# GRU recurrence of a four-layer kernel: input share in blocks of 16 steps by 4 quarters, reset gate first, update gate's sigmoid in rows

**Profiler page.** How to read it: one execution, slowest core, us unless ns; L and a number is a source line. 1 busy time by engine, 2 the same in 40 slices (tenths; PEclk the granted TensorE clock), 3 DMA queues, 4 the chain that set the end, 5 groups by cost and what they waited for, 6 DMA issues and landing times.

```text
span 483.7 us, 18726 instructions; the slowest of 8 cores (473.2 to 483.7 us)
## 1 busy us (share of the span) xinstructions
PE 355.6 (74%) x8412; PEld 271.5 (56%) x8412; DVE 237.0 (49%) x991; ACT 150.8 (31%) x602; POOL 28.7 (6%) x42
## 2 busy tenths in 40 slices
PE   3055999777799999888887666666666666666664
PEld 2012434433679899787576555555555555555553
DVE  3464443654433334331455655555555555555554
ACT  1002235366323223412232332333323323323332
POOL 8200000000011001120000000000000000000000
PEclk9555557979999999998899999999999999999998
DMA  2423619996000000000000000000000000000000
GB/s 69 118 80 91 210 57 281 332 283 193 1 1 1 2 1 1 1 1 0 3 5 4 3 4 5 4 4 4 4 4 5 4 3 4 5 3 4 5 4 24
DMA packets 12294, 22.12 MB, mean 46 GB/s; under 512 B 2450, under 2 KB 9590, under 8 KB 11958
## 3 DMA queue, kind: packets, MB, share of 16 engines
q1 hardware_dynamic: 11904, 20.82, 14.0%
q10 hardware_dynamic: 310, 0.10, 0.1%
HBM read 19.43 MB, written 1.44 MB: 43 GB/s over the span
## 4 chain that ended last, share of the span: by engine, by line
DVE 19%; PE 19%; ACT 11%; issue 3%; DVEq 0%
PE ps L1739 18%; DVE work L1824 7%; ACT work L1788 5%; ACT work L1790 5%; DVE work L1833 5%; DVE work L1825 5%; DVE work L1827 2%; PE ps L1730 1%; PE ps L1779 0%; DVE gi L1809 0%; DVE work L1840 0%; PE ps L1736 0%; DVEq L1723 0%; DVE ps L1819 0%
## 5 line engine op out<-in xcount | busy, mean ns | idle before, releaser
L1739 PE MATMUL ps<-w_hh,work 128*2 128x128 f32 (+1 forms) x4096 | 108.0, 246 | 72.8 <-DVE work L1833 72.8
L1739 PEld LDWEIGHTS ps<-w_hh,work 128*2 128x2 f32 x4096 | 82.6, 85 | 98.1 <-DVE work L1833 96.5
L1739 PE MATMUL ps<-gi,ident 128*2 128x64 f32 (+1 forms) x3072 | 80.3, 237 | 0.8 <-DVE ps L1819 0.8
L1786 ACT ACTIVATE work<-work 128x4 f32<-128x4 f32 x128 | 26.5, 207 | 163.5 <-DVE work L1824 163.5
L1824 DVE STREAM_TRANSPOSE work<-ps 128x64 f32<-128x64 f32 x128 | 32.3, 252 | 68.2 <-PE ps L1739 68.0
L1739 PEld LDWEIGHTS ps<-gi,ident 128*2 128x2 f32 x3072 | 62.0, 85 | 2.4 <-DVE ps L1819 1.2
L1833 DVE TENSOR_TENSOR_SCAN work<-work 128x12 f32<-128x12 f32 x128 | 23.4, 183 | 35.2 <-ACT work L1790 35.2
L1822 DVE STREAM_TRANSPOSE work<-ps 128x64 f32<-128x64 f32 x128 | 35.9, 280 | 0.7 <-PE ps L1739 0.7
L1825 DVE STREAM_TRANSPOSE work<-ps 128x64 f32<-128x64 f32 x128 | 33.6, 262 | 0.0
L904 DVE TENSOR_REDUCE cols<-ps 128x2 f32<-128x512 f32 x32 | 21.2, 688 | 24.5 <-PE ps L401 24.0
L401 PE MATMUL ps<-ring 75*128 75x256 bf16 x64 | 18.5, 413 | 18.5 <-DMA ring<-k_scratch 17.2
(11 more groups left out here) (188 smaller groups left out, 417.1 us busy)
## 6 DMA issues: line engine op xcount, KB each, us to landing
big<-in_L_cond_qkv_w SPq DMA_DIRECT2D x1, 6144.0 KB, 24.4
ring<-in_L_cond_out_w SPq DMA_DIRECT2D x1, 2048.0 KB, 29.3
ring<-in_L_cond_ffn_w SPq DMA_DIRECT2D x2, 1024.0 KB, 23.0
cond_w<-in_L_cond_ada_w SPq DMA_DIRECT2D x1, 1536.0 KB, 6.9
ring<-q_scratch SPq DMA_DIRECT2D x4, 288.0 KB
ring<-k_scratch SPq DMA_DIRECT2D x4, 288.0 KB
k_scratch<-work SPq DMA_DIRECT2D x4, 192.0 KB, 6.3
w_qkv<-in_L_cond_W_qkv SPq DMA_DIRECT2D x1, 768.0 KB, 7.6
```

The costliest lines, as they stand in the source:

```text
L1739: return nc.tensor.matmul(m.ps[SLAB * j:SLAB * j + B, g + t % 2, 0:w.free_size()], state, w, tile_position=(0, SLAB * j), skip_group_check ...
L1786: nc.scalar.activation(rz.rearrange("p (c s) -> p c s", s=2)[:, :, 1], r_cols[:, 0:COLS], ACT.Sigmoid).then_inc(pair_s, 1)
```

**Old kernel.**

| | before |
|---|---|
| time, median of 3 (lowest to highest) | 485.9 us (485.22 to 486.24) |
| span of the profiled execution, slowest core | 483.7 us |
| other cores' spans, from | 473.2 us |
| PE busy | 355.6 us (74%), 8412 instructions |
| DVE busy | 237.0 us (49%), 991 instructions |
| ACT busy | 150.8 us (31%), 602 instructions |
| chain that ended last, by engine | DVE 19%, PE 19%, ACT 11%, issue 3% |
| first and last state scan start | 238.5 and 479.8 us |

**Reference program.**

```python
def _L3_cond_ref(initial_state, inputs, W_ih, W_hh, b_ih, b_hh):
    B, T, D = (16, 128, 256)
    def cell(h, x):
        gi = x @ W_ih + b_ih
        gh = h @ W_hh + b_hh
        i_r, i_z, i_n = jnp.split(gi, 3, axis=-1)
        h_r, h_z, h_n = jnp.split(gh, 3, axis=-1)
        r = jax.nn.sigmoid(i_r + h_r)
        z = jax.nn.sigmoid(i_z + h_z)
        n = jnp.tanh(i_n + r * h_n)
        h_new = (1.0 - z) * n + z * h
        return (h_new, h_new)
    xs = jnp.swapaxes(inputs, 0, 1)
    _, hs = jax.lax.scan(cell, initial_state, xs)
    return jnp.swapaxes(hs, 0, 1)
...
x = x + _L3_cond_ref(cond_2048, x, L3_cond_W_ih, L3_cond_W_hh, L3_cond_b_ih, L3_cond_b_hh)
```

**Patch.**

- The share of the input is kept in `gi` in 8 blocks of 16 steps. The partition of an element is 32 times its quarter plus twice the step plus the batch row, and the free axis holds the quarter's 64 units of four gates. Block 0 is computed ahead of step 0, block c+1 in steps 1 to 4 of block c, and its bias is added by VectorE in steps 6 and 7.
- It is copied to PSUM by three products a step, with 98 columns of the identity as stationary operand, instead of twelve on the narrow tiles. The wait for the update gate's transposition ahead of it goes. The input's share of the candidate lies beside the update gate, in the same bank.
- The recurrent products are in three groups, reset, hidden, update, each 64 columns wide, each with its own semaphore.
- The update gate's sigmoid runs on the rows in PSUM (64 columns), ahead of the transposition, which goes from SBUF to the places that the state scan reads. VectorE runs it behind the candidate's scan.
- The biases are loaded by quarter, and the transposed input is stored with the batch row innermost.

```diff
-HALVES = B
-STEPS = N // HALVES
 SLAB = 32
+STEPS = SLAB // B
+BLOCKS = N // STEPS
...
-        m.gi = sb("gi", [P, HALVES, 4 * D])
+        m.gi = sb("gi", [P, BLOCKS, 4 * UNITS])
...
-            pool.wait_ge(m.gru_loaded, 16 * 7)
-            nc.gpsimd.tensor_tensor(m.gi_bias[:, 0, 0:2 * D], m.gi_bias[:, 0, 0:2 * D], m.gi_bias[:, 1, 0:2 * D], ALU.add)
-            nc.gpsimd.tensor_copy(m.gi[:].rearrange("p h (j g f) -> p h j g f", j=QUADS, g=4)[:, :, :, 1],
-                                  m.gi_bias[:, 1, 2 * D:].rearrange("p (j f) -> p j f", j=QUADS).unsqueeze(1).broadcast_to([P, HALVES, QUADS, UNITS]))
+            pool.wait_ge(m.gru_loaded, 16 * GRU_LOADS)
+            nc.gpsimd.tensor_tensor(m.gi_bias[:, 0, 0:2 * UNITS], m.gi_bias[:, 0, 0:2 * UNITS], m.gi_bias[:, 1, 0:2 * UNITS], ALU.add)
+            nc.gpsimd.tensor_copy(m.gi[:].rearrange("p c (g f) -> p c g f", g=4)[:, :, 1],
+                                  m.gi_bias[:, 1, 2 * UNITS:].unsqueeze(1).broadcast_to([P, BLOCKS, UNITS]))
...
-        nc.scalar.activation(m.x3T[:].rearrange("p k (h b t) -> p b k h t", h=HALVES, b=B)[:, c],
-                             bank(s.X3B, 0, D).rearrange("p (k h t) -> p k h t", k=KT, h=HALVES), ACT.Copy).then_inc(s.x3T_s, 1)
+        nc.scalar.activation(m.x3T[:].rearrange("p k (t b) -> p b k t", b=B)[:, c],
+                             bank(s.X3B, 0, D).rearrange("p (k t) -> p k t", k=KT), ACT.Copy).then_inc(s.x3T_s, 1)
...
-    bih, bhh = a["L3_cond_b_ih"], a["L3_cond_b_hh"]
-    sp.dma_start(m.gi_bias[:, 0], bih.unsqueeze(0).broadcast_to([P, 3 * D])).then_inc(m.gru_loaded, 16)
-    sp.dma_start(m.gi_bias[:, 1], bhh.unsqueeze(0).broadcast_to([P, 3 * D])).then_inc(m.gru_loaded, 16)
+    for i, bias in enumerate((a["L3_cond_b_ih"], a["L3_cond_b_hh"])):
+        quads = bias.rearrange("(g j f) -> j g f", g=3, j=QUADS)
+        for j in range(QUADS):
+            sp.dma_start(m.gi_bias[SLAB * j:SLAB * (j + 1), i].rearrange("p (g f) -> p g f", g=3),
+                         quads[j].unsqueeze(0).broadcast_to([SLAB, 3, UNITS])).then_inc(m.gru_loaded, 16)
...
-    RH, Z, NI, GI, LATER = 0, 2, 4, 4, 6
-    GATES = ((0, 2 * D), (2 * D, 3 * D))
-    PIECES = 3 * D // P
-    piece = lambda i: m.ps[:, LATER + i // 4, i % 4 * P:(i % 4 + 1) * P]
+    names = ("gru_bias gru_block_ps gru_gi gru_zeroed gru_first gru_injected gru_r_ps gru_h_ps gru_z_ps gru_ni_turned "
+             "gru_r_turned gru_z_rows gru_n_and_z gru_r_and_hidden gru_npre gru_state gru_back_ps gru_summed gru_stored").split()
+    (bias_s, block_ps, gi_s, zeroed, set_s, injected, r_ps, h_ps, z_ps, ni_turned,
+     r_turned, z_rows_s, nz_s, pair_s, npre_s, state_s, back_ps, summed, stored) = [sem(x) for x in names]
+
+    R, HID, Z, GI = 0, 2, 4, 6
+    PARTS = (slice(0, UNITS), slice(UNITS, 3 * UNITS))
+    REACH = SLAB * (QUADS - 1) + B
     bank = lambda g, t: m.ps[:, g + t % 2, 0:UNITS]
-    hidden = lambda t: m.ps[:, RH + t % 2, UNITS:2 * UNITS]
+    added = lambda t: m.ps[:, Z + t % 2, UNITS:2 * UNITS]
...
     spread = lambda v: v.rearrange("p (c k) -> p k c", k=KT)
+    z_cols = z3.rearrange("p (c k s) -> p k c s", k=KT, s=3)[:, :, :, 2]
     half = lambda s: halves.rearrange("p (c k s) -> p k c s", k=KT, s=2)[:, :, :, s]
 
     w_quads = m.w_hh[:].rearrange("p k (g j f) -> p k j g f", g=3, j=QUADS)
-    w_rh, w_z = w_quads[:, :, :, 0:3:2], w_quads[:, :, :, 1]
+    w_r, w_z, w_h = w_quads[:, :, :, 0], w_quads[:, :, :, 1], w_quads[:, :, :, 2]
+    w_in = m.w_ih[:].rearrange("p k (g j f) -> p k j g f", g=3, j=QUADS)
...
         @block.tensor
         def _(pe):
-            pe.wait_ge(m.dma_w[1], 16)
-
-            for c, (lo, hi) in enumerate(GATES):
-                for k in range(KT):
-                    mm = nc.tensor.matmul(m.ps[:, GI + c, 0:hi - lo], x3T[:, k, 0], m.w_ih[:, k, lo:hi], start=(k == 0), stop=(k == KT - 1))
-                mm.then_inc(gi_ps, 1)
-
-            def later_share(i):
-
-                i, k = divmod(i, KT)
-                nc.tensor.matmul(piece(i), x3T[:, k, 1], m.w_ih[:, k, i * P:(i + 1) * P], start=(k == 0), stop=(k == KT - 1)).then_inc(later_ps, 1)
+            def block_share(c, part, k):
+
+                gates = (slice(0, 1), slice(1, 3))[part]
+                for j in range(QUADS):
+                    mm = nc.tensor.matmul(m.ps[SLAB * j:SLAB * (j + 1), GI + c % 2, PARTS[part]], m.x3T[:, k, SLAB * c:SLAB * (c + 1)],
+                                          w_in[:, k, j, gates], start=(k == 0), stop=(k == KT - 1),
+                                          tile_position=(0, SLAB * j), skip_group_check=True)
+                if k == KT - 1:
+                    mm.then_inc(block_ps, 1)
+
+            def inject(t):
+
+                c, at = divmod(t, STEPS)
+                if at == 0:
+                    pe.wait_ge(gi_s, 2 * (c + 1))
+                for g, f in ((R, slice(0, 1)), (HID, slice(1, 2)), (Z, slice(2, 4))):
+                    mm = nc.tensor.matmul(m.ps[0:REACH, g + t % 2, 0:gi[:, c, f].free_size()], m.ident[:, B * at:B * at + REACH],
+                                          gi[:, c, f], start=True, stop=False, skip_group_check=True)
+                mm.then_inc(injected, 1)
 
             def product(g, t, j, state, w, **flags):
                 return nc.tensor.matmul(m.ps[SLAB * j:SLAB * j + B, g + t % 2, 0:w.free_size()], state, w,
                                         tile_position=(0, SLAB * j), skip_group_check=True, **flags)
-
-            def inject(t):
-
-                h, at = divmod(t, STEPS)
-                if at == 0:
-                    pe.wait_ge(gi_s, 2 if h == 0 else 2 + PIECES)
-                if t >= 2:
-                    pe.wait_ge(z_turned, t - 1)
-                for g, f in ((RH, slice(0, 2)), (Z, 2), (NI, 3)):
-                    for j in range(QUADS):
-                        mm = product(g, t, j, m.ident[:, at::STEPS], gi[:, h, j, f], start=True, stop=(g == NI))
-                mm.then_inc(injected, 1)
 
             def gates(t):
                 if t > 0:
                     pe.wait_ge(state_s, t)
                 state = triple(t).rearrange("p (b k) s -> p k b s", k=KT)
-                for g, w_g, done in ((RH, w_rh, rn_ps), (Z, w_z, z_ps)):
+                for g, w_g, done in ((R, w_r, r_ps), (HID, w_h, h_ps), (Z, w_z, z_ps)):
+                    if g == Z:
+                        pe.wait_ge(ni_turned, t + 1)
                     for k in range(KT):
                         for j in range(QUADS):
                             mm = product(g, t, j, state[:, k, :, 1], w_g[:, k, j], start=False, stop=(k == KT - 1))
                     mm.then_inc(done, 1)
 
+            pe.wait_ge(m.dma_w[1], 16)
+            for part in range(2):
+                for k in range(KT):
+                    block_share(0, part, k)
             pe.wait_ge(zeroed, 1)
             pe.wait_ge(set_s, 1)
             inject(0)
             for t in range(N):
                 gates(t)
+                c, at = divmod(t, STEPS)
+                if c + 1 < BLOCKS and 1 <= at <= 4:
+                    block_share(c + 1, (at - 1) // KT, (at - 1) % KT)
                 if t + 1 < N:
                     inject(t + 1)
-                if t < KT * PIECES:
-                    later_share(t)
 
 
             pe.wait_ge(state_s, N)
             every = states.rearrange("p (t s) -> p t s", s=STRIDE)
             for b in range(B):
                 for k in range(KT):
-                    mm = nc.tensor.transpose(m.ps[:, RH + b, k * P:(k + 1) * P], every[:, 2:N + 2, 3 * (KT * b + k) + 1], m.ident[:])
+                    mm = nc.tensor.transpose(m.ps[:, R + b, k * P:(k + 1) * P], every[:, 2:N + 2, 3 * (KT * b + k) + 1], m.ident[:])
                 mm.then_inc(back_ps, 1)
 
         @block.scalar
@@ -1784,8 +1792,8 @@
             for t in range(N):
                 act.wait_ge(r_turned, t + 1)
                 nc.scalar.activation(rz.rearrange("p (c s) -> p c s", s=2)[:, :, 1], r_cols[:, 0:COLS], ACT.Sigmoid).then_inc(pair_s, 1)
-                act.wait_ge(z_turned, t + 1)
-                nc.scalar.activation(z3.rearrange("p (c s) -> p c s", s=3)[:, :, 2], z_cols[:, 0:COLS], ACT.Sigmoid).then_inc(nz_s, 1)
+                act.wait_ge(z_ps, t + 1)
+                nc.scalar.activation(z_rows, bank(Z, t), ACT.Sigmoid).then_inc(z_rows_s, 1)
                 act.wait_ge(npre_s, t + 1)
                 nc.scalar.activation(triple(t)[:, :, 0:3:2], npre.rearrange("p (c s) -> p c s", s=2)[:, :, 1:2].broadcast_to([P, COLS, 2]),
                                      ACT.Tanh).then_inc(nz_s, 1)
@@ -1797,48 +1805,43 @@
             v.memset(z3, 0.0).then_inc(bias_s, 1)
             v.memset(states[:, 0:2 * STRIDE], 0.0).then_inc(bias_s, 1)
             dve.wait_ge(bias_s, 2)
-            dve.wait_ge(m.gru_loaded, 16 * 7)
-            v.memset(z3.rearrange("p (c s) -> p c s", s=3)[:, :, 1], -1.0)
+            dve.wait_ge(m.gru_loaded, 16 * GRU_LOADS)
```

(74 more changed lines are left out.)

**Outcome.** New time over old: 0.9588, so faster.

| | before | after |
|---|---|---|
| time, median (lowest to highest) | 485.9 us (485.22 to 486.24) | 465.89 us (464.91 to 467.99) |
| span of the profiled execution, slowest core | 483.7 us | 466.3 us |
| first and last state scan start | 238.52 and 479.81 us | 238.40 and 462.41 us |
| usual step, scan to scan | 1.90 us | 1.74 us |
| PE, DVE, ACT busy | 355.6, 237.0, 150.8 us | 393.9, 279.8, 149.7 us |

The ratio after to before is 0.9588, 95% interval 0.9555 to 0.962: 20 us less. In some runs of any kernel the cores of a die show a lower granted clock and the time is longer (here 500.8 us for the kernel before, 489.5 with the sigmoid on columns, 530.66 and 545.51 with products added on one tile); medians and ratios leave these out.

What follows compares the result with a forecast made beforehand. The prediction took the latency of the recurrence's closed chain, 128 steps of 1.90 us, as the bound. Its terms, 22 + 3.5 - 5 = 20.5 us saved, gave 466 us, range 456 to 476 us.

Steps and rivals of the forecast that it cites:

- The chain: Recurrence: reset alone ends 0.22 us earlier, update sigmoid moves to rows; step 1.73 us, 0.17 shorter, 22 us in 128 steps.
- Injection and shares: Recurrence steps: six dense records fit; next block's share sticks out 0.15 us in 28 steps, 4 us back, VectorE's additions 1.
- Start: Ahead of step 0: the whole first half's input share no longer stands there; about 3.5 of 5.1 us go.
- The fear on record: TensorE becomes the limit if tile switches drain the array and dense records cost 0.19 us: step 1.95, 490 us; slower 0.08.

**Why the prediction was right, and where its terms were not.**

**Main cause.** The recurrence is 128 times one closed chain, and the changed kernel shortens it from 1.90 to 1.74 us: 127 steps between first and last state scan took 241.3 us before and 224.0 after. Time 465.89 us against 485.9, ratio 0.9588; predicted 466. With the reset gate first but the update gate's sigmoid on columns the kernel took 471.11 us (step 1.78); with the sigmoid on rows but the reset transposition waiting for the hidden products 486.6 (one run, step 1.91); with neither 486.01 (step 1.91). So, with the dense injection in place, reset-first brings 15 us by itself, and the sigmoid on rows 5 more, but only on top of it.

**The chain was right within 0.05 us at each point.** Forecast: the reset transposition starts 0.22 us earlier, because a gate's 64 columns cost 0.22 us of streaming; measured 0.21 (0.48 us behind the first product instead of 0.69). From the end of one state scan (420.70) the forecast had candidate's scan at 1.05, update products' end at 0.96, state scan at 1.54, step 1.73; measured 1.09, 0.91, 1.57 and 1.74. Some durations were off, in both senses: the hidden transposition took 0.30, not 0.26 us, and the update gate's 0.29, not 0.21; its sigmoid on rows took 0.22, not 0.27, and so all came out nearly level. VectorE, not ScalarE, now holds the chain, as forecast, by little: it has no pause from the reset transposition to the state scan, and tanh ends 0.02 us before its last transposition. The predicted 22 us (0.17 us a step) were 0.158 x 128 = 20.2.

**Injection and shares: the term was too large.** Forecast: six dense records fit, and the next block's share sticks out by 0.15 us in 28 steps, with VectorE's additions 5 us in all. The six loads took 0.59 us, not 0.73; two of the four steps with a share took about 1.76 us instead of 1.74, some 0.3 us in all, and the additions nothing measurable. In their place came stalls of TensorE's instructions, which the forecast did not have: up to 0.46 us in single steps, some 1.5 us on the profiled core, less on most others (first to last scan 222.4 to 224.0 us). Five of the eight stalled steps of the profiled core are the third or fifth of a block, in or directly behind a step whose share makes it 124 instructions instead of 108.

**Start: the term was too large as well.** Forecast -3.5 us; from the share's first product to the first state scan 7.40 us became 5.26, -2.1, and the first step gave 1.0 back (2.74 us). The granted clock was 0.50 there (the lower of the two levels, 1.2 GHz) after TensorE had been busy for only 1.1 of the 3 us from 230 to 233; in the kernel before, the 4.5 us of dense products that stood there bore the low clock themselves, and it was back at 1.00 for the first step. On three cores of the kernel before the clock had stayed at 1.00, and the stretch of 7.40 us took 5.7. With TensorE's pauses ahead of the GRU filled by unused products the clock stayed at 1.00 and the first scan came 1.2 us sooner; the time, 466.24 us, did not change measurably, and seven of the eight cores still had a slow first step (2.11 to 2.69 us), now by a wait for instructions. Terms: 20.2 + 1.1 - 2 = 19.3 us, against the forecast 22 + 3.5 - 5 = 20.5. That the total was hit within a microsecond is in part luck: the chain came out 1.8 us smaller, the start 2.4 us smaller and the losses 3 us smaller than forecast. (485.9 less 20.5 is 465.4, not 466.)

**What the prediction passed over.** It gave the dense injection only a cost, and asked whether its products would fit. The dense injection gains nothing by itself (486.01 us without the other two parts), but nothing is gained without it: with twelve narrow products in its place, all else as changed, the kernel took 514.19 us. TensorE then needs 147.5 instructions a step, the shares included, and its instructions arrived in blocks of 256 (16 KB) every 3.77 us: 2.17 us a step, as measured. With narrow injection and the old, 0.17 us longer chain the time was nearly the same, 512.51 us (one run), and eight unused one-column products a step in the changed kernel, in its shadow, made it 506.13 us (one run). That it is the blocks the pauses say themselves: all 61 over 0.25 us with narrow injection are a whole multiple of 128 loads and 128 products apart, and end 1.2 to 1.6 us after a block has landed. The kernel before, with 112 instructions in 1.90 us, stayed below this limit, and so does the changed one, with 108 in 1.74 (111.5 with the shares), by little: a block every 4.0 us. Splitting the products into three groups alone would have raised them from 56 to 72 pairs.

The fear on record, that dense records of 0.19 us and a switch of tiles would make TensorE the limit at 490 us, did not come true: the six dense loads took 0.59 us together, and 0.36 us of pause were left.

**What to carry to other kernels.**

In a recurrence, write down the step's chain from the trace and re-time it by operation; that gave 1.73 for a measured 1.74 us. Then count TensorE's instructions too, a load and a matmul for each record: here about one per 14.5 ns was all that arrived, however small the products were, and a wide product that does the work of many narrow ones is worth its longer stream. Parts of a change can be worth nothing singly and much together, so undo them one by one and jointly before crediting one.

**What the runs showed of the hardware.**

- TensorE's instruction queue brought a packet of 16 KB (256 instructions) every 3.6 to 3.9 us on average wherever TensorE was short of them (narrow injection, both runs with added products, all cores), 3.2 us at the least. Beyond that demand TensorE paused for up to 1.6 us at a time, put down to "issue", often in the midst of a group of products. With narrow injection, 57 to 63 such pauses over 0.25 us on each of the eight cores all stood at the same place of the stream of 256 instructions, and ended 1.2 to 1.6 us after a packet had landed.
- At a granted clock of 1.00, loads and products of 64 columns on four tiles in turn followed one another at about 14 ns; with one column, 16 loads on four tiles took 0.21 us, and 18 on one tile 0.54 us.
- The same 32x32 transposition of the hidden gate's 64 columns from PSUM took 0.30 us where reset came first (the update products were still running beside it) and 0.25 where reset waited for the hidden products (there the injection ran beside it). The reset transposition took 0.25 us in both, with products running beside it in both; the cause of the difference was not sought.
